# Scores contracted over 32 rows, one Q copy, narrower V, layer norms on GpSimd, unread matmuls

### What does this kernel compute?

```python
x = x + tanh(g_xattn[0]) * xattn(layernorm(x), ctx, ctx)    # 16 heads, DH = 8, 64 tokens a sequence
x = x + tanh(g_ffn[0]) * moe(layernorm(x))                  # 8 experts, the best 2
x = x + tanh(g_xattn[1]) * bidaf(layernorm(x), ctx)
x = x + tanh(g_ffn[1]) * moe_lowrank(layernorm(x))

wq = (q @ wq_w.T + wq_b).reshape(b, t, H, DH)               # wk, wv alike
scores = einsum('bthd,bshd->bhts', wq, wk) / sqrt(DH)
attn = einsum('bhts,bshd->bthd', softmax(scores), wv).reshape(b, t, d)
return attn @ wo_w.T + wo_b
```

### Which lines change?

A score matmul contracts over the 32 rows of its group only, from one Q copy of all 128 rows; two groups, on different rows and in different banks, are issued in turn, so that a unit has two batches of eight matmuls in place of four of four. Ahead of each batch two bfloat16 matmuls of 512 columns write the two banks and nobody reads what they write. The second batch stands after `r_lg`, and `a_pv` of groups 0 and 1 has moved ahead of it. V is projected to 64 columns, and VectorE's copy multiplies it with the mask that places the even and odd heads. The norms of `xn` (from the fifth unit on) and of `xr` move from VectorE to GpSimd.

```diff
-        QT = sb("QT", [P, 2, NG, 2 * P])
+        QT = sb("QT", [P, 2, 2 * P])
@@ GpSimd
+            def norm(u, dst):
+                for c in range(2):
+                    last = nc.gpsimd.tensor_scalar(dst[:, c, :], xs[:, u * 2 + c, :], ln[:, u * 2 + c, 0:1],
+                                                   ln[:, u * 2 + c, 1:2], ALU.subtract, ALU.mult)
+                return last
+            def a_ln(u):
+                pool.wait_ge(S("ln0"), 1 + U4)
+                pool.wait_ge(S("a_xt"), u - 1)
+                norm(u, xn[:, u % 2]).then_inc(S("a_ln"), 1)
+            def r_ln(w):
+                pool.wait_ge(S("ln1"), 2 + w)
+                if w >= 2:
+                    pool.wait_ge(sent_s[w % 2], (w - w % 2) * 32)
+                norm(w, xr[:, w % 2]).then_inc(S("r_ln"), 1)
...
+            def body_a(u):
+                if has(u + 1):
                     rstd(1, u + 1, 2)
+                    r_ln(u + 1)
+                if has(u + 5):
+                    a_ln(u + 5)
                 second_weight(1, u, 2)
-                send(u, s)
+                send(u, u % 2)
@@ ScalarE, a_qks
-                for g in range(NG):
-                    rows_g = slice(32 * g, 32 * (g + 1))
-                    nc.scalar.activation(QT[rows_g, s, g, :], bank[4][rows_g, 0:2 * P], ACT.Identity, bias=bqs[rows_g], scale=float(DH) ** -0.5)
+                nc.scalar.activation(QT[:, s, :], bank[4][:, 0:2 * P], ACT.Identity, bias=bqs[:], scale=float(DH) ** -0.5)
@@ VectorE
-                nc.vector.tensor_copy(Vb[:, s, :, :, 0:16],
-                                      bank[5][:].rearrange("p (b h d) -> p b h d", b=4, d=16)).then_inc(S("a_vs"), 1)
+                nc.vector.tensor_tensor(Vb[:, s, :, :, 0:16].rearrange("p b h (e d) -> p (b h) e d", e=2),
+                                        bank[5][:, 0:2 * P].rearrange("p (m d) -> p m d", d=DH).unsqueeze(2).to_broadcast([P, 4 * NH // 2, 2, DH]),
+                                        cst[:, C_VM:C_VM + 2].unsqueeze(1).unsqueeze(3).to_broadcast([P, 4 * NH // 2, 2, DH]),
+                                        ALU.mult).then_inc(S("a_vs"), 1)
...
             def a_max(u, g):
-                v.wait_ge(S("a_s"), u * 4 + (g + 1))
+                v.wait_ge(S("a_s"), u * 2 + (g // 2 + 1))
@@ TensorE
-                        last = mm(bank[5][L * e:L * (e + 1), P * b:P * (b + 1)], cT[:, s, L * b:L * (b + 1)],
-                                  wv_eo[:, e, :], start=True, stop=True)
+                        last = mm(bank[5][L * e:L * (e + 1), L * b:L * (b + 1)], cT[:, s, L * b:L * (b + 1)],
+                                  wv_s[:].rearrange("p (h e d) -> p h e d", e=2, d=DH)[:, :, e, :], start=True, stop=True)
...
-            def a_s(u, s, g):
-                if g == 0:
+            def a_s(u, s, gg):
+                if gg == 0:
                     pe.wait_ge(S("a_qks"), u + 1)
-                wait(pe, S("a_sub"), u * 4 + (g - 1))
+                wait(pe, S("a_sub"), u * 4 + 2 * gg)
+                for g in range(2):
+                    mm(bank[g][:], onb[:], rbias[:, 0:1, :].to_broadcast([P, 4, D]), start=True, stop=True)
                 for p in range(2):
                     for b in range(2):
                         t = P * p + L * b
-                        last = mm(bank[g % 2][L * b:L * (b + 1), 256 * p:256 * (p + 1)], QT[:, s, g, t:t + L],
-                                  Kb[:, s, :, t:t + L], start=True, stop=True)
+                        for g in (2 * gg, 2 * gg + 1):
+                            rows_g = slice(32 * g, 32 * (g + 1))
+                            last = mm(bank[g % 2][L * b:L * (b + 1), 256 * p:256 * (p + 1)], QT[rows_g, s, t:t + L],
+                                      Kb[rows_g, s, :, t:t + L], start=True, stop=True)
                 last.then_inc(S("a_s"), 1)
@@ TensorE, it_a
-                if has(u + 1):
-                    a_s(u + 1, 1 - s, 1)
                 if has(u - 2):
                     r_x(u - 2, s)
                 if has(u):
                     a_pt(u, s, 2)
-                if has(u + 1):
-                    a_s(u + 1, 1 - s, 2)
-                if has(u):
+                    a_pv(u, s, 0)
                     a_pt(u, s, 3)
                 if has(u - 1):
                     a_y(u - 1)
+                if has(u):
+                    a_pv(u, s, 1)
                 if has(u - 2):
                     r_lg(u - 2)
                 if has(u + 1):
-                    a_s(u + 1, 1 - s, 3)
+                    a_s(u + 1, 1 - s, 1)
                 if has(u):
-                    a_pv(u, s, 0)
-                    a_pv(u, s, 1)
+                    a_pv(u, s, 2)
                 if has(u + 2):
                     a_qk(u + 2, s)
                 if has(u):
-                    a_pv(u, s, 2)
                     a_pv(u, s, 3)
```

More of the change, by code:

```diff
@@ L125, in flamingo @@
         wq_s, wk_s, wv_s, wo_s = (sb(n, [P, D]) for n in ("wq_s", "wk_s", "wv_s", "wo_s"))
-        wv_eo = sb("wv_eo", [P, 2, D])
         bqs = sb("bqs", [P, 1])
@@ L369, in _ @@
                 if u == 1:
-                    sp.wait_ge(fill, 11)
+                    sp.wait_ge(fill, 9)
                     for h in range(HALVES):
@@ L414, in _ @@
             nc.gpsimd.memset(rbias[:], 0.0).then_inc(fill, 1)
-            nc.gpsimd.memset(wv_eo[:], 0.0).then_inc(fill, 1)
             nc.gpsimd.memset(zero[:], 0.0).then_inc(fill, 1)
@@ L418, in _ @@
             nc.gpsimd.memset(chosen[:], 0.0).then_inc(fill, 1)
-            nc.gpsimd.memset(QT[:], 0.0).then_inc(fill, 1)
             nc.gpsimd.memset(w1c[:], 0.0).then_inc(fill, 1)
             pool.dma_start(f0g_s[:], f0_wg).then_inc(ld_f0g, 16)
-            pool.wait_ge(fill, 11)
+            pool.wait_ge(fill, 9)
             def rstd(k, u, n):
@@ L455, in fetch @@
                                                  bass.IndirectOffsetOnAxis(ap=gidx[:, s, j:j + 1], axis=0)).then_inc(back_s[s], 16)
+            def norm(u, dst):
[12 more added lines that the diff above has]
+                norm(w, xr[:, w % 2]).then_inc(S("r_ln"), 1)
             with pool.Fori(0, U4) as u:
                 rstd(0, u, 4)
+            a_ln(4)
             rstd(1, 0, 2)
+            r_ln(0)
             def w12_low(e):
                 pool.wait_ge(S("w12_h"), e + 1)
[L463 to L467, removed]
+                nc.gpsimd.tensor_tensor(f0w12_l[:, e, :], f0w12_s[:, e, :], f0w12_h[:, e, :], ALU.subtract).then_inc(S("w12_l"), 1)
+            def body_a(u):
+                if has(u + 1):
                     rstd(1, u + 1, 2)
+                    r_ln(u + 1)
+                if has(u + 5):
+                    a_ln(u + 5)
                 second_weight(1, u, 2)
-                send(u, s)
+                send(u, u % 2)
             def zero_after(h):
@@ L478, in zero_after @@
                     pool.dma_start(sent[bass.ds(r, P), :], zero[:]).then_inc(S("tails"), 16)
[L480 to L485, removed]
+            for u in range(UA):
+                body_a(u)
+                if u < E:
+                    w12_low(u)
                 if u == UH + 1:
@@ L562, in _ @@
             a.wait_ge(prep, 3)
-            a.wait_ge(fill, 11)
+            a.wait_ge(fill, 9)
             def r_xts(v):
@@ L725, in _ @@
             v.wait_ge(ld_attn, 64)
-            v.wait_ge(fill, 11)
+            v.wait_ge(fill, 9)
             nc.vector.tensor_copy(bvb[:], colv[:, BV:BV + 1].to_broadcast([P, P]))
@@ L729, in _ @@
             nc.vector.tensor_scalar(rowv[:, R_BO:R_BO + D], rowv[:, R_BO:R_BO + D], tg[:, 0:1], None, ALU.mult).then_inc(prep, 1)
[L730 to L733, removed]
             nc.vector.tensor_copy(w1c[:].rearrange("p c m -> p (c m)")[:, 0:16:5], colv[:, W1S:W1S + 1].to_broadcast([P, 4])).then_inc(prep, 1)
@@ L870, in second_weight @@
                 nc.vector.tensor_tensor(w2, w1, pe2[:, 0:n], ALU.mult).then_inc(S("w"), 1)
[L873 to L877, removed]
             def r_mask(w):
@@ L1006, in it_a @@
             def it_a(u, s):
-                if has(u + 3):
+                if isinstance(u, int) and u + 3 < 4:
                     wait(v, S("a_xt"), u + 2)
-                    if isinstance(u, int):
-                        v.wait_ge(S("ln0"), 2 + (u + 3) // 2 if u + 3 < 4 else 1 + U4)
+                    v.wait_ge(S("ln0"), 2 + (u + 3) // 2)
                     norm(u + 3, 2, xn[:, 1 - s], "a_ln")
@@ L1020, in it_a @@
                     r_pos(u - 3)
-                if has(u - 2):
-                    r_ln(u - 2, s)
                 if has(u - 3):
@@ L1146, in _ @@
                     r_pos(n - 2)
-                    r_ln(n - 1, (n - 1) % 2)
                     r_own(n - 2)
@@ L1159, in _ @@
                     marked(n - 1)
-                if t == 4:
-                    r_ln(n, n % 2)
                 if t == 5:
@@ L1404, in _ @@
             mm = nc.tensor.matmul
-            pe.wait_ge(prep, 7)
+            pe.wait_ge(prep, 6)
```

(2 more changed lines are left out.)

### What does the profiler show before the change?

One profiled execution on the slowest core, in us unless ns is written; L12 is line 12 of the kernel. 1 busy time (PEld: TensorE's weight loads), 2 busy tenths in 40 slices (PEclk: granted clock), 3 DMA queues, 4 the chain that ended last, 5 costly groups with the idle time before them and its releaser, 6 DMA issues.

```text
span 654.4 us, 14989 instructions
## 1 busy us (share of the span) xinstructions
PE 531.1 (81%) x4438; PEld 423.2 (65%) x4439; DVE 411.3 (63%) x1690; ACT 318.0 (49%) x775; POOL 231.9 (35%) x328
## 2 busy tenths in 40 slices
PE   0688988888888898778998388767878779699998
PEld 0356666666655677666887277555666567689997
DVE  4756877777777667556755056545247557578874
ACT  0367666656666654334555044335244234265554
POOL 3400144544443634445002604342706732232220
PEclk9989999999999978788999589778679769979999
DMA  9302000100001110123523223221311211001101
GB/s 272 155 9 83 10 30 29 32 25 24 24 24 33 59 34 19 44 74 110 146 82 89 65 64 85 73 64 38 83 38 54 68 40 33 1 2 34 32 18 49
DMA packets 48120, 36.72 MB, mean 56 GB/s; under 512 B 6466, under 2 KB 43970, under 8 KB 47812
## 3 DMA queue, kind: packets, MB, share of 16 engines
q1 hardware_dynamic: 31332, 21.13, 10.9%
q0 software_dynamic: 4640, 9.45, 5.1%
q10 hardware_dynamic: 12096, 5.51, 3.0%
HBM read 22.44 MB, written 13.63 MB: 55 GB/s over the span
## 4 chain that ended last, share of the span: by engine, by line
PE 56%; issue 13%; DVE 11%; ACT 10%; another core or an unknown queue 6%; POOL 2%; POOLq 1%; DVEq 1%; DMA 0%; ACTq 0%
PE bank L1412 12%; PE bank L1442 7%; PE bank L1602 6%; PE bank L1768 4%; PE bank L1588 4%; ACT Kb L544 3%; PE bank L1590 3%; PE bank L1589 3%; ACT QT L542 3%; PE bank L1706 2%; DVE Pr L800 2%; PE bank L1489 2%; PE bank L1694 2%; PE bank L1755 1%
## 5 line engine op out<-in xcount | busy, mean ns | idle before, releaser
L443 POOL DMA_INDIRECT sent<-xr,rowu x64 | 62.8, 981 | 101.6 <-DVE rowu L905 86.9
L1442 PE MATMUL bank<-Kb,QT 128*64 128x256 f32 x512 | 74.0, 414 | 25.5 <-ACT Kb L544 24.2
L1602 PE MATMUL bank<-f0w_s,aT 128*128 x320 | 54.7, 297 | 21.8 <-DVE yb L1105 17.5
L428 POOL TENSOR_TENSOR ve<-mv,half 128x4 f32<-128x4 f32 (+1 forms) x40 | 9.7, 243 | 174.7 <-DVE mv L763 174.6
L454 POOL DMA_INDIRECT yg<-done,gidx x64 | 62.2, 971 | 24.1 <-issue 18.6
L796 DVE TENSOR_REDUCE mx<-bank 128x8 f32<-128x512 f32 x64 | 44.1, 689 | 37.8 <-PE bank L1442 28.8
L1442 PEld LDWEIGHTS bank<-Kb,QT 128*64 128x64 f32 x512 | 33.2, 144 | 47.7 <-issue 21.4
L1602 PEld LDWEIGHTS bank<-f0w_s,aT 128*128 128x128 f32 x320 | 46.0, 207 | 25.0 <-issue 24.6
L1099 DVE TENSOR_TENSOR act<-sil,bank 128x256 f32<-128x256 f32 x80 | 33.6, 420 | 43.8 <-ACT sil L603 32.0
L550 ACT ACTIVATE Pr<-Pr 128x512 f32<-128x512 f32 x64 | 36.8, 623 | 45.9 <-DVE Pr L800 45.9
L603 ACT ACTIVATE sil<-bank 128x256 f32<-128x256 f32 x80 | 30.7, 384 | 50.0 <-PE bank L1590 42.3
(11 more groups left out here) (220 smaller groups left out, 1349.8 us busy)
## 6 DMA issues: line engine op xcount, KB each, us to landing
xb<-sent SPq DMA_DIRECT2D x80, 64.0 KB
done<-yb ACTq DMA_DIRECT2D x80, 64.0 KB
xs<-x_dram SPq DMA_DIRECT2D x4, 512.0 KB, 6.8
cT<-ctx_t_dram SPq DMA_DIRECT2D x16, 128.0 KB, 2.1
f0w_s<-f_w_dram SPq DMA_DIRECT2D x1, 2048.0 KB, 10.2
cT<-ctx_t_dram SPq DMA_DIRECT2D x8, 256.0 KB, 3.0
ctk<-ctx_tok_dram SPq DMA_DIRECT2D x8, 256.0 KB, 3.3
out_dram<-xs SPq DMA_DIRECT2D x8, 256.0 KB, 2.3
```

The source lines that it names most:

```text
L443: nc.gpsimd.indirect_dma_start(sent, bass.IndirectOffsetOnAxis(ap=rowu[:, s, 2 * k + c:2 * k + c + 1], axis=0), xr[:, s, c, :], None).then ...
L1442: last = mm(bank[g % 2][L * b:L * (b + 1), 256 * p:256 * (p + 1)], QT[:, s, g, t:t + L], Kb[:, s, :, t:t + L], start=True, stop=True)
L1602: last_mm = mm(bank[2][:, 0:D], aT[:, 1 - k, j, :], f0w3_s[:, bass.ds(e, 1), j, :].rearrange("p e n -> p (e n)"), start=j == 0, stop=j == 1)
```

### What were the times without the change?

| | before |
|---|---|
| median of 3 runs | 655.52 us (650.48 to 659.17) |
| profiled execution: time, span | 656.08 us, 654.4 us |
| busy PE, VectorE, ScalarE, GpSimd | 81%, 63%, 49%, 35% |
| chain that ended last | PE 56%, issue 13%, VectorE 11%, ScalarE 10% |
| granted TensorE clock, 64 to 200 us | 1.00 |
| granted TensorE clock, 350 to 550 us | 0.80 to 0.86 |

### What happened to the run time?

The kernel now needs 7.8% more time.

| | before | changed |
|---|---|---|
| median of ten runs | 654.27 us (650.48 to 659.17) | 720.66 us (705.21 to 726.01) |
| ratio to before | 1 | 1.0783 (1.0721 to 1.0844) |
| profiled execution: time, span | 656.08, 654.4 us | 715.35, 713.7 us |
| granted TensorE clock, whole span | 0.919 | 0.809 |

The changed kernel is slower by 7.8%.

A forecast was written before the change was run, and what follows sets the result against it. No engine full, a ring of waits bounds each unit: 2.6 us more against 1.4 us less, about 1.2 us longer. Fifteen rings add 18 us, less 3 us for preparation and ends: 670 us, range 644 to 697.

The forecast's parts named there:

- The mechanism: VectorE's third maximum waits for the second score batch, ending near 8.3 us; the last subtraction ends at 13.0, not 10.35.
- The savings: Between units, three of ScalarE's four Q copies go, 1.41 us; four score matmuls overlap, so a batch stays about as long.
- the sum that made a unit 1.2 us longer: Per attention unit: 2.6 us more up to VectorE's last subtraction, 1.4 us less for Q copies, about 1.2 us longer.
- 2.6 us for the late batch: On VectorE, everything from the third maximum on follows the late second score batch, ending the last subtraction 2.6 us later.
- 1.4 for the Q copies: On ScalarE at the end of a unit, three of four Q copies are taken off, 1.41 us less.
- The unread matmuls: On TensorE ahead of each score batch, two matmuls add some 0.45 us for both where they overlap.

### Why was the prediction right in direction and wrong in size?

The forecast was slower, 670 us with a range of 644 to 697; measured were 720.66 us and a ratio of 1.078. The main cause of the loss is TensorE's new order, two score batches of two head groups in place of four of one, with the second one late: with the old order alone put back, and the 32-row contraction, the single Q copy, the narrow V, the GpSimd norms and as many unread matmuls kept, the kernel took 646.09 us, 0.994 of before.

- *The mechanism was right.* I said that the third maximum would have to wait for the late second batch, and that the rest of VectorE's list would follow it. VectorE waits 4.6 us there in a unit whose score batches ran at the upper clock level (1.00) and 7.1 in one at the lower (0.50); with four batches the longest wait in a unit was 0.64 us. Moving the second batch up, ahead of the output projection, one V group and the gate logits, cut the wait to 2.77 us and brought 680.42 us, ratio 1.050. The rest of the wait belongs to the pairing: a batch needs both banks, so it cannot begin before VectorE has finished with both. The Trainium skill, "TensorEngine Tiling (Array Packing)", section "Restrictions and Gotchas", says that row tiles which run side by side must write different banks; no run here tried one bank.
- *The savings were right in size.* One Q copy of 0.46 us stands for four, and 16 score records overlap in 1.09 us.
- *The step that failed* is the sum that made a unit 1.2 us longer (2.6 us for the late batch, less 1.4 for the Q copies). It took every duration at the clock of the kernel before, and it let the scores begin when the K copies end. Units came to 19.41 us in place of 14.97, so 4.4 us more. I never asked what a longer wait does to the clock: it averages 0.62 from 60 to 220 us and was 1.00 before, and it stays at half through whole units, in which the records show TensorE busy for 6.75 to 8.00 of every 8 us. That stretches the very matmuls on which VectorE waits. The sum had the second batch end near 8.3 us after the start of the first, unread matmuls included; in the trace the third maximum begins 9.6 us after that start in the unit with the upper level and 13.2 in the one at half. And in these two units TensorE reaches the first unread matmul 0.9 and 1.4 us after the K copies have ended, still at transposes and the V projection at half clock, where it waited 1.17 us for the copies before. So more than half of the 1.4 us saved on the Q copies is not felt.
- *How the loss divides.* From the first score to the end of the K copies a unit takes 13.2 us in the old order, 15.8 in the new order in the unit with the upper level, and 19.2 (168.66 to 187.85) in the one at half. So the late, paired batches cost about what I gave them (2.6 us, unread matmuls included), and the clock 3.4 us more in such a unit; the late start comes on top. Six of the eleven units came to 17.4 to 17.6 us, five to 21.1 to 22.8.
- *The clock is a part, and not a cause by itself.* Ten more unread matmuls a unit, in TensorE's gap, raised it to 0.87 and cut the time to 679.66 us, ratio 1.048. The 32-row matmuls alone do not bring it down: in the old order they ran at 0.99. In the new order 128 rows gave 0.80 at 731.51 us, in one run, so there the rows may have a share. An exact split of the time is open: 22 unread matmuls in the gap, meant to give it, ran past the K copies (700.86 us).
- *The unread matmuls* had about 0.45 us a batch in the sum. They took 0.52 us ahead of a batch at the upper level, close to that, but 0.97 at the lower (167.69 to 168.66), and without them the kernel took 678.80 us in one run, 1.048 of the kernel before in place of 1.078. By that run they make some three of the eight per cent in this order, while the kernel in the old order, with as many of them, took 0.994 of before.

The Trainium skill, "TensorE: Matmul & The Clock Gate", section "Why this matters for your kernels", advises to keep TensorE busy so that the clock stays up. The gap filled with ten matmuls agrees (0.62 to 0.87); four matmuls in the path do not (0.68 without, 0.62 with them).

### What carries over to other kernels?

Before two steps are merged into one, look at what the neighbour engine does between them: with two banks, two groups to a batch made TensorE and VectorE take turns here, where one group to a batch let them overlap, and the faster matmuls didn't pay for that. Where the clock is at its upper level and a change adds waiting for TensorE, work the sum out at the lower level too: here the same stretch of a unit was 2.6 us longer at the upper level and 6.0 at the lower. A copy made shorter saves time only if the engine that waits for it has nothing else left to do. Work that only keeps an engine busy, as the unread matmuls do, belongs behind what others wait for, and it has to end before the next work that counts.

### What did the runs show of the hardware?

- TensorE can be busy in 8.00 of 8 us by the records and stay at half clock for several such stretches (0.50 from 168 to 208 us, with 6.75 to 8.00 us busy in each 8). A busy row at 0.50 is slow matmuls, not much work. In the 8 us just before it fell the records have 6.70 us busy; the kernel before kept 1.00 through a stretch with 5.76. What in the new order brings it down was not settled.
- At full clock the end of a unit's last score batch by the records can lie well ahead of its release: the records end at 157.24 us, and VectorE began at 159.31; in the kernel before, at 1.00 too, it is 144.53 and 146.12. At half clock they agree (180.77 and 180.84), and for the first batch they agree at full clock (151.65 and 151.72). Why the last one comes late at full clock no run shows.
- VectorE's product of 128x2 took 1.3 to 1.4 us in place of 0.15 in the seven units in which it ran together with a GpSimd operation on two 128x512 tiles (1.27 us); elsewhere the two did not overlap.
- A norm of 128x128 takes 790 ns on GpSimd and 344 on VectorE. In the changed kernel the pair for the next unit is done 3.7 us before TensorE transposes it (167.38 and 171.05); in the old order at full clock that is 0.7 us (103.05 and 103.72), so there it has nearly become a new limit.
